# Squared norms of the routing step: from VectorE sums to TensorE matmuls

## What was changed

The squares are no longer taken of XN with tokens on partitions, but of its transpose, with features on partitions (`sqT`, two buffers). The sum over the features is then a matmul with a one-column right side, minus the squared scale (`nsc2`, now 128 x 1 in place of 128 x 128). For each tile TensorE so does two matmuls where it did one: 128 x 8 against the centroids, and 128 x 1 for the norm, with the squares as stationary operand; the result is a ninth column beside the eight distances in PSUM. VectorE's `norms` and its semaphore are gone, and `route` reads the norm from PSUM. ScalarE squares batch b-2 right behind the copy of batch b-1, and waits for TensorE's distances of two batches back where it waited for VectorE's norms of four back. TensorE does the distances of batch b-2 where it did b-1. The broadcast load of the scale (128 rows) is gone.

```diff
--- before.py
+++ after.py
@@ -118,7 +118,6 @@
         H0 = -(-FIRST // NQ)
         LAST = 6
         EARLY = FIRST - 4
-        LAGD = 1
         STATIC = 16
         assert NST * NCH * NE == 9 * HID and NST % TPS == 0 and END + 3 >= B + 6
 
@@ -135,8 +134,7 @@
         wmix = sb("wmix", [P, 2, 3, D])
         w_out = sb("w_out", [P, D])
         scale_c = sb("scale_c", [P, 1])
-        nsc2 = sb("minus_scale_sq", [P, D])
-        nx = two("minus_xn_norms", [P, CH])
+        nsc2 = sb("minus_scale_sq", [P, 1])
         cT = sb("cT", [P, NE])
         cTsq = sb("cTsq", [P, NE])
         cT2 = sb("cT2", [P, NE])
@@ -152,7 +150,7 @@
         RR = sb("RR", [P, 2, NT])
         nmr = sb("nmr", [P, NT])
         rsq = sb("rrms_sq", [P, NT])
-        sq = [sb(f"xn_sq{i}", [P, TB, D]) for i in range(NQ)]
+        sqT = two("sqT", [P, SEQ])
         nd = sb("nd", [P, CH, NE])
         best = sb("best", [P, CH])
         takes = sb("takes", [P, CH, NE])
@@ -210,8 +208,7 @@
         s_xn = sem("xn_ready")
         s_tr = sem("xn_transposed")
         s_xnT = sem("xnT_ready")
-        s_sq = sem("xn_squared")
-        s_nx = sem("xn_norms_ready")
+        s_sq = sem("xnT_squared")
         s_dist = sem("distances_in_psum")
         s_hot = sem("experts_chosen")
         s_cnt = sem("ranks_in_psum")
@@ -317,8 +314,7 @@
             for c in range(2):
                 sp.dma_start(X[:, part(c), :], xv[:, part(c), :]).then_inc(s_x[c], 16)
             for dst, src in ((w0[:, :, :], l0_w), (cols[:, :], l0_cols), (cT[:, :], centT),
-                             (scale_c[:, :], rms_scale.rearrange("a d -> d a")),
-                             (nsc2[:, :], rms_scale.to_broadcast([P, D]))):
+                             (scale_c[:, :], rms_scale.rearrange("a d -> d a"))):
                 sp.dma_start(dst, src).then_inc(s_w, 16)
             for c in range(2, NCH):
                 sp.dma_start(X[:, part(c), :], xv[:, part(c), :]).then_inc(s_x[c], 16)
@@ -469,7 +465,7 @@
                 dve.scalar_tensor_tensor(XN[:, part(c), D + 1], rr, 0.5, rr, ALU.mult, ALU.mult).then_inc(s_rsq, 1)
 
             def setup():
-                dve.wait_ge(s_w, 16 * 5)
+                dve.wait_ge(s_w, 16 * 4)
                 dve.wait_ge(s_const, 2)
                 dve.memset(pp[:, 0:1], NEG_INF)
                 dve.memset(XN[:, :, D + 2:ROW], 0.0)
@@ -479,7 +475,7 @@
                 dve.memset(tot[:, :, 0:1], 0.0)
                 dve.memset(nxt[:, :], 0.0)
                 dve.tensor_scalar(thresholds[:, :], iota_t[:, 0:CH], float(P), None, ALU.mult)
-                dve.scalar_tensor_tensor(nsc2[:, :], nsc2[:, :], -1.0, nsc2[:, :], ALU.mult, ALU.mult)
+                dve.tensor_scalar(nsc2[:, :], scale_c[:, :], scale_c[:, 0:1], -1.0, ALU.mult, ALU.mult)
                 dve.tensor_scalar(cT2[:, :], cT[:, :], scale_c[:, 0:1], 2.0, ALU.mult, ALU.mult)
 
                 dve.tensor_scalar(w_out[:, :], w0[:, 3, :], 0.25, None, ALU.mult)
@@ -491,20 +487,11 @@
                     last = dve.tensor_scalar(wmix[:, 1, j, :], w0[:, j, :], ommix[:, j:j + 1], None, ALU.mult)
                 last.then_inc(s_setv, 1)
 
-            def norms(b):
-                c, at = b // (CH // TB), b % (CH // TB)
-                dve.wait_ge(s_sq, b + 1)
-                for j in range(TB):
-                    last = dve.scalar_tensor_tensor(sq[b % NQ][:, j, :], sq[b % NQ][:, j, :], 1.0, nsc2[:, :], ALU.mult, ALU.mult,
-                                                    accum_out=nx[c % 2][:, TB * at + j:TB * at + j + 1])
-                last.then_inc(s_nx, 1)
-
             full = [P, CH, NE]
 
             def route(c):
 
                 dve.wait_ge(s_dist, (c + 1) * CH // TB)
-                dve.wait_ge(s_nx, (c + 1) * CH // TB)
                 if c == 0:
                     dve.wait_ge(s_ny, 1)
                     dve.tensor_copy(nny[:, :], psP[:, 0:NE]).then_inc(s_setv, 1)
@@ -512,9 +499,9 @@
                 rms_factors(c)
                 dve.wait_ge(s_rsq, c + 1)
                 ch = sc
-                d = psD[c % 2][:, 0:CH * NE].rearrange("p (t e) -> p t e", e=NE)
-                dve.tensor_tensor(best[:, :], nx[c % 2][:, :], rsq[:, part(c)], ALU.mult)
-                ch(dve.tensor_tensor(nd[:, :, :], d, RR[:, 1, part(c)].unsqueeze(2).broadcast_to(full), ALU.mult))
+                d = psD[c % 2][:, 0:CH * (NE + 1)].rearrange("p (t e) -> p t e", e=NE + 1)
+                dve.tensor_tensor(best[:, :], d[:, :, NE], rsq[:, part(c)], ALU.mult)
+                ch(dve.tensor_tensor(nd[:, :, :], d[:, :, 0:NE], RR[:, 1, part(c)].unsqueeze(2).broadcast_to(full), ALU.mult))
                 ch(dve.tensor_tensor(nd[:, :, :], nd[:, :, :], nny[:, :].unsqueeze(1).broadcast_to(full), ALU.add))
                 ch(dve.tensor_tensor(nd[:, :, :], nd[:, :, :], best[:, :].unsqueeze(2).broadcast_to(full), ALU.add))
                 ch(dve.tensor_reduce(best[:, :], nd[:, :, :], AX.X, ALU.max))
@@ -637,9 +624,6 @@
                 s = number(quad, p)
                 e, m, w = (lag(quad, p, k) for k in (2, 4, 5))
 
-                if 0 < s <= B // NQ:
-                    for b in range(NQ * s - NQ, NQ * s):
-                        norms(b)
                 if runs(e[0]):
                     exponents(*e)
                 if s in (0, 1):
@@ -681,9 +665,9 @@
                 act.copy(xnT(b), psT[b % 2][:, 0:SEQ]).then_inc(s_xnT, 1)
 
             def square(b):
-                act.wait_ge(s_xn, b + 1)
-                after(act, s_nx, b - NQ + 1)
-                act.activation(sq[b % NQ][:, :, :], XN[:, TB * b:TB * b + TB, 0:D], ACT.Square).then_inc(s_sq, 1)
+                act.wait_ge(s_xnT, b + 1)
+                after(act, s_dist, b - 1)
+                act.activation(sqT[b % 2][:, :], xnT(b), ACT.Square).then_inc(s_sq, 1)
 
             def keys_values(t, q):
                 act.wait_ge(s_kvp, t + 1)
@@ -746,8 +730,8 @@
                         normalize(NQ * s + i)
                     if 0 <= NQ * s + i - 1 < B and s <= B // NQ:
                         copy_xnT(NQ * s + i - 1)
-                    if intake(quad, p):
-                        square(NQ * s + i)
+                    if 0 <= NQ * s + i - 2 < B and s <= B // NQ:
+                        square(NQ * s + i - 2)
 
                 experts(quad, p, 0)
                 take(0)
@@ -785,12 +769,14 @@
 
             def distances(b):
                 c, at = b // (CH // TB), b % (CH // TB)
-                pe.wait_ge(s_xnT, b + 1)
+                pe.wait_ge(s_sq, b + 1)
                 if at == 0:
                     after(pe, s_hot, c - 1)
                 for j in range(TB):
-                    to = (TB * at + j) * NE
-                    last = pe.matmul(psD[c % 2][:, to:to + NE], xnT(b)[:, j * P:(j + 1) * P], cT2[:, :], start=True, stop=True)
+                    to = (TB * at + j) * (NE + 1)
+                    pe.matmul(psD[c % 2][:, to:to + NE], xnT(b)[:, j * P:(j + 1) * P], cT2[:, :], start=True, stop=True)
+                    last = pe.matmul(psD[c % 2][:, to + NE:to + NE + 1], sqT[b % 2][:, j * P:(j + 1) * P], nsc2[:, :],
+                                     start=True, stop=True)
                 last.then_inc(s_dist, 1)
 
             def ranks(c):
@@ -875,8 +861,8 @@
                 def take(i):
                     if intake(quad, p):
                         flip(NQ * s + i)
-                    if 0 <= NQ * s + i - LAGD < B and s <= B // NQ:
-                        distances(NQ * s + i - LAGD)
+                    if 0 <= NQ * s + i - 2 < B and s <= B // NQ:
+                        distances(NQ * s + i - 2)
 
                 transposes(quad, p, 0)
                 take(0)
```

## What the kernel has to compute

```python
def _dist2(x, y):
    nx = jnp.sum(x ** 2, axis=-1)[..., :, None]
    ny = jnp.sum(y ** 2, axis=-1)[..., None, :]
    return nx + ny - 2.0 * (x @ y.T)

# layer zero, x is the layer-normed input, 32 x 256 x 128
xn = _rms_norm(x, scale)                          # x * scale * rsqrt(mean(x^2) + eps)
ids = jnp.argmin(_dist2(xn, centroids), axis=-1)  # one of 8 experts for each token
for e in range(8):
    h = xn @ up_w[e]
    a, g = jnp.split(h, 2, axis=-1)
    y = (a * silu(g)) @ down_w[e]
    out = jnp.where((ids == e)[..., None], y, out)
g = silu(out + x)
x = x0 + s * g                                    # s: the recurrent mix of the same x
```

## Where the time went without the edit

| what | value |
|---|---|
| median of 3 runs | 1317.41 us (1313.5 to 1319.0) |
| the profiled execution: its time, and its span in the trace | 1313.5 us, 1311.6 us |
| TensorE matmuls busy | 1147.0 us (87% of the span) |
| VectorE (DVE) busy | 1035.7 us (79%) |
| ScalarE (ACT) busy | 816.4 us (62%) |
| GpSimd (POOL) busy | 598.0 us (46%) |
| mean granted TensorE clock | 0.931 of full speed |

### One profiled run, no edit

The page is one execution under the profiler, slowest core; times in us unless marked ns, Lnnn a source line. Parts: engine busy times, 40 slices in busy tenths (PEclk is TensorE's granted clock), DMA queues, the critical chain, the costliest instruction groups (busy, mean ns, idle before and its releaser), DMA issues.

```text
span 1311.6 us, 30853 instructions
## 1 busy us (share of the span) xinstructions
PE 1147.0 (87%) x9562; PEld 778.9 (59%) x9563; DVE 1035.7 (79%) x2450; ACT 816.4 (62%) x1730; POOL 598.0 (46%) x1017
## 2 busy tenths in 40 slices
PE   3767389999961799999999999999999999999994
PEld 2655266666641566666666666666666666666651
DVE  6789979999966577888788878887878787877761
ACT  3564357777750266676667666766676666666663
POOL 4587757777763333434343334333433343334210
PEclk9676689999995799999999999999999999999997
DMA  9411111111111322332233223322332233223300
GB/s 260 141 42 40 33 38 46 47 44 46 48 31 37 89 55 64 87 85 60 62 87 87 59 61 88 84 63 62 87 81 66 60 84 81 70 60 76 86 17 10
DMA packets 147951, 89.23 MB, mean 68 GB/s; under 512 B 73056, under 2 KB 137056, under 8 KB 147552
## 3 DMA queue, kind: packets, MB, share of 16 engines
q1 hardware_dynamic: 143712, 78.92, 23.7%
q0 software_dynamic: 4096, 8.53, 2.4%
HBM read 55.91 MB, written 31.47 MB: 67 GB/s over the span
## 4 chain that ended last, share of the span: by engine, by line
PE 61%; ACT 3%; DVE 3%; issue 2%; DMA 1%; POOL 0%; POOLq 0%; SPq 0%; DVEq 0%; ACTq 0%
PE PS L1769 10%; PE PS L1872 9%; PE PS L1759 6%; PE PS L1747 5%; PE PS L1830 5%; PE PS L1810 4%; PE PS L1857 4%; ACT PT L1619 3%; PE PS L1717 3%; PE PS L1889 3%; PE PS L1783 2%; PE PS L1817 2%; PE PS L1854 2%; PE PS L1724 1%; PE PS L1881 1%
## 5 line engine op out<-in xcount | busy, mean ns | idle before, releaser
L1399 DVE TENSOR_REDUCE bm<-PS 128x16 f32<-128x1024 f32 x256 | 312.2, 1220 | 51.7 <-PE PS L1747 50.3
L1619 ACT ACTIVATE PT<-PS 128x1024 f32<-128x1024 f32 x256 | 262.4, 1025 | 89.6 <-PE PS L1759 89.2
L1769 PE MATMUL PS<-PT,V 128*32 128x256 f32 x2048 | 138.8, 389 | 2.3 <-ACT PT L1619 2.2
L1872 PEld LDWEIGHTS PS<-Vf,PTr 128*128 128x128 f32 x1024 | 119.8, 192 | 17.4 <-issue 17.4
L1872 PE MATMUL PS<-Vf,PTr 128*128 128x65 f32 x1024 | 128.7, 279 | 0.0
L1759 PE MATMUL PS<-QS,KS 51*128 51x256 bf16 x1024 | 101.0, 275 | 14.6 <-ACT PT L1619 11.4
L1747 PE MATMUL PS<-KS,QS 48*128 48x256 bf16 x1024 | 100.1, 273 | 6.8 <-DVE bm L1399 3.9
L1421 DVE TENSOR_REDUCE nmf<-PS 128x4 f32<-128x1024 f32 x64 | 78.4, 1225 | 31.1 <-PE PS L1830 27.8
L1600 ACT ACTIVATE PTr<-PS 128x1024 f32<-128x1024 f32 x64 | 65.6, 1024 | 46.8 <-PE PS L1857 46.8
L1219 POOL TENSOR_TENSOR zt<-zt,S 128x256 f32<-128x256 f32 x32 | 23.5, 733 | 147.0 <-DVE zt L1319 147.0
L1769 PEld LDWEIGHTS PS<-PT,V 128*32 128x32 f32 x2048 | 53.8, 110 | 52.0 <-issue 18.9
(11 more groups left out here) (248 smaller groups left out, 2827.5 us busy)
## 6 DMA issues: line engine op xcount, KB each, us to landing
wsel<-in_qkv_w SPq DMA_DIRECT2D x128, 96.0 KB
parts_dram<-parts SPq DMA_DIRECT2D x32, 384.0 KB, 3.4
QS<-parts_dram SPq DMA_DIRECT2D x64, 96.0 KB
KS<-parts_dram SPq DMA_DIRECT2D x64, 96.0 KB
xs_dram<-zero_t SPq DMA_DIRECT2D x1, 4752.0 KB, 26.8
xs_t<-xs_dram SPq DMA_DIRECT2D x72, 66.0 KB, 1.8
ys_dram<-ys_t SPq DMA_DIRECT2D x72, 64.0 KB, 1.6
QS<-parts_dram SPq DMA_DIRECT2D x64, 64.0 KB
```

The lines of the kernel that those rows point to most:

```text
L1399: dve.tensor_reduce(bm[:, i // 2, :, 2 * (i % 2):2 * (i % 2) + 2, :].rearrange("p q r b -> p r q b"), bS.rearrange("p (r q b k) -> p r q b ...
L1619: act.activation(PT[i % 4][:, :, :], bT.rearrange("p (r k) -> p r k", r=2), ACT.Exp).then_inc(s_exp, 1)
L1769: last = pe.matmul(bC[j * VC:(j + 1) * VC, 0:SEQ], V2[q][:, kt, 4 * g + j, :], PT[(2 * g + j // 2) % 4][:, j % 2, kt * SEQ:(kt + 1) * SEQ] ...
L1872: last = pe.matmul((bF1, bF2)[i][:, at:at + RD + 1], PTr[i][:, j, kt * SEQ + qt * P:kt * SEQ + (qt + 1) * P], Vf[q % 2][:, kt, 2 * i + j, ...
```

## A guess before measuring

VectorE was taken to pace the intake, bounding the gain at 24 us; TensorE then takes over, leaving about 5 us, with a faster clock 9: 1317.4 - 9 = 1308 us, 8 times in 10 between 1296 and 1319.

## Measured

Run time went up by 1.0%.

The changed kernel takes 1329.24 us (median of 5 runs, 1327.87 to 1336.21) beside 1318.13 us for the kernel before (5 runs, 1313.5 to 1319.03): ratio 1.0102, interval 1.0076 to 1.0128. By the medians it is 11 us slower; the ratio, which rests on more executions, gives 13 us (10 to 17). The profiled executions have spans of 1325.0 us against 1311.6 us.

What follows compares the result with a forecast made beforehand.

Steps and rivals of the forecast that it cites:

- What the matmuls add, 25 us of TensorE: Intake, TensorE: one norm column costs as much as eight distance columns, 0.79 us a batch, 25 us for all 32.
- VectorE sets the pace, and its sums are 24.0 us: Intake: VectorE, busy 45.9 of 48 us, is relieved of 19.0 + 5.0 = 24.0 us, which bounds the gain.
- The order (distances a batch later, squares ahead of them and behind the copies): Intake: the forecast time counts no cost for it; later distances delay the choice of experts only in the slower case.
- TensorE at 90 of 95 us still leaves 5 us to gain: Intake, 28 to 123 us: with 22 us more, TensorE becomes the limit; about 5 us come back at today's clock.
- The clock may rise as gaps close: Intake: the granted clock, 0.57 to 0.70, may rise with gaps closed; a somewhat faster TensorE gives a few us more.
- The case for a slower kernel: Intake: low clock, later choice of experts, 2 us more per pair of steps: 8 us slower, 1325 us; chance 0.15.

## Review

### Why the prediction was wrong

The main cause of the loss: 64 norm matmuls in f32, two passes each, on an engine whose intake had little free time that they could use. Added to the kernel before with everything else kept, they made it 1.0103 times as long (14 us); taken out of the changed kernel, they brought it back to 0.9988 of the kernel before. What VectorE was relieved of was worth 9 us by itself, and the new order of the work took about 7 us of that back.

- **What the matmuls add, 25 us of TensorE: near enough.** The prediction took one column to be as dear as eight. One norm takes 0.42 us at the lower clock, two passes of 326 ns mean that overlap, and the distances' passes take 321 ns. TensorE's busy time grew by 27.6 us from before to after (1147.0 to 1174.6), by 23.5 us when only the matmuls were added to the kernel before, and fell by 18.2 us when only they were taken out of the changed one. The size is that uncertain because one execution differs from another: the five kernels with the same 9562 passes, the one before among them, read 1147.0 to 1159.0 us. With squares and scale in bf16 the same sum is one pass, 0.03 us to the next matmul, and the kernel took 1.0001 times the time of before. The Trainium skill, page "TensorE: Matmul & The Clock Gate", section "Weight-path perf modes — Fast Weight Load (FWL) and DoubleRow", says that the fast weight load is used for 128 weights of a type that is not FP32. The trace shows little of it: one load of bf16 squares took 291 ns (median), beside 333 ns for each of the two loads that f32 needs. What clearly changed is that there is one load and one pass in place of two; why the one pass is hidden almost wholly stays open.

- **VectorE sets the pace, and its sums are 24.0 us: right on the pace, wrong on the size.** 19.0 + 5.0 counts time twice, as the accumulator's read lies under the next sum: a tile takes 0.21 us from start to start, and the two groups together are 19.1 us. VectorE's whole busy time fell by 17.9 us with the change, and by 15.2 us with the sums left out of the kernel before and nothing else moved; 8.7 us came back then. With the sums done twice VectorE had 12.9 us more, and the kernel lost 11 us. So work added to VectorE showed almost in full, and work taken from it a little over half. Work added to TensorE alone, 23.5 us, cost 14 us. The reading that fits all of this is that the two engines were nearly level, in a loop in which each waits for the other (distances on TensorE, choice on VectorE, ranks on TensorE, row numbers on VectorE).

- **The order (distances a batch later, squares ahead of them and behind the copies) was put at nothing in the sum: wrong, once VectorE is relieved.** Distances one batch later cost 2.6 us, or nothing, in the kernel before (ratio 1.0020, 0.9994 to 1.0045). Without the sums, the order of the change ate the relief: 0.9934 with the old order, 0.9988 with the new one, 7 us (2 to 12, an estimate from the two intervals). VectorE waited 3.7 us for the distances in the one and 20.7 us in the other. How the 7 us divide between the later distances and the squares, which now stand ahead of them, was not tried, and the broadcast load of the scale, gone in the one and kept in the other, was not separated either: with the new order and no norm matmuls TensorE's matmuls waited 0.2 us for squares, its weight loads 7.5 us.

- **TensorE at 90 of 95 us still leaves 5 us to gain: the step that made the forecast fail.** A sum of busy times is a floor for one engine, not the length of a stretch in which it also has to wait for others. TensorE could not run through: over the intake it waits 10.5 us for normalized tiles and 6.8 us for the choice ahead of the ranks, and VectorE in turn waits 32.3 us for it. So the added passes did not fit into the 27 us of gaps. Of the 18 to 28 us that they add, 14 to 15 us came out as time, and the row numbers of the last tiles were written 12.7 us later.

- **The clock may rise as gaps close: not in the profiled execution.** From 60 to 100 us the granted clock was 0.50, its lower level of 1.2 GHz, with TensorE busy about 85% of the time; before, it was 0.67 there. The cost of that looks small: the distances' passes took 321 ns after and 312 ns before on the mean. It was not isolated, but the matmuls cost 14 us also on top of the kernel before.

- **The case for a slower kernel**, given a chance of 0.15, named a clock that stays low, the later distances and 8 us of added wait ahead of the ranks, 1325 us in all. Its sign came, and its time was near, in part by luck: TensorE's wait ahead of the ranks was 6.8 us over the intake where it was 6.2 before, and the added matmuls, not the order, carry most of the loss.

The parts, as shares of the kernel before: sums gone 0.9934, with the new order on top 0.9988, with the matmuls on top 1.0102. The relief brought 9 us, the order took 7 of them, and the matmuls took 15 more.

### What to carry to other kernels

Moving work to an engine that has gaps is only free if the gaps are of the kind that work can fill: put the added passes beside the gaps of the same loop. Here more than half of the added time showed. A high busy share beside a second engine at 70% of the time can be right about who sets the pace today and still promise too much; ask what the second engine will look like once the first is relieved, and whether a lag that was hidden behind the removed work comes to light. Before two groups of a profile are added up, look on the timeline whether one lies under the other. A sum by matmul against one column is as dear in f32 as one against eight; in bf16 it was nearly free here.

### What the runs showed of the hardware

A one-column f32 matmul with a 128x128 stationary operand costs as much as one of eight columns: 0.326 us mean for a pass against 0.321 us, two passes for each. At the lower clock the two passes hold the next matmul off by 0.42 us, at a granted clock of 1.00 by 0.23 us (117.04 to 117.27 in the changed kernel). In bf16 it was one pass of 0.17 us at the lower clock, and the instruction behind it started 0.03 us later.

On VectorE a 128x128 sum with an accumulator and the read of that accumulator do not add up: the next sum starts with the read, 0.21 us after the one before (0.28 and 0.08 us long).

The column of the granted clock could not be trusted here before its first change in an execution. In the kernel before with the matmuls added it reads 1.00 from 28 to 100 us, while its passes take as long as those at 0.50 in the changed kernel. First two lines of that kernel's timeline, at a clock given as 1.00, then two of the changed one's, at 0.50:

```profile
63.34 0.57 PE L793 MATMUL PS<-cT,S 128*128 128x8 f32 x2
63.76 0.57 PE L795 MATMUL PS<-cT,S 128*128 128x1 f32 x2
```

```profile
100.96 0.57 PE L777 MATMUL PS<-cT,S 128*128 128x8 f32 x2
101.39 0.56 PE L778 MATMUL PS<-minus_scale_sq,sqT 128*128 128x1 f32 x2
```

The column has to be read beside the spacing of passes of a known kind.
